# A rotation layer ahead of three transformer blocks: row first, halves of the partitions, column tiles, pairs

## What was changed

- The pivot row's matmul goes ahead of the column products in a step, and starts when the first of three row blocks is reflected (`q_a0`); the products with blocks 1 and 2 wait for the rest (`q_at`). VectorE multiplies the row by the sign as it reads it.
- Batches 0 to 3 lie in partitions 0 to 63 and batches 4 to 7 in 64 to 127. The products of the two halves are issued alternately, on separate row and column quadrants of TensorE; VectorE works on 128x256 in place of 64x512.
- A modulation step issues four products into column tiles at partitions 0, 32, 64 and 96: three steps for a layer in place of twelve.
- The Neumann series gets both triangles from one product and squares one power ahead.
- The apply takes batch p with batch p + 4, with transposes of the next pair issued between the products, straight from `x_sb`; the first pair's transposes stand in steps 58 and 59, and the first layer norm stands after the second pair.

```diff
-ADA_AT = (13, 28, 50)
+ADA_AT = (15, 24, 33)
+X_AT = (58, 59)
+HB = B // 2
 # VectorE, qr_step(j)
+                V.tensor_scalar(isg, ident[0:KC, jj], sgnh, None, ALU.mult)
-                    V.tensor_copy(row_q[:, rest], ps[0:KC, 7, rest])
+                    V.tensor_scalar(rs_q[:, rest], ps[0:KC, 7, rest], sgnh, None, ALU.mult)
...
-                link(V.tensor_tensor(nb, sgnh, nb2, ALU.mult))
...
+                reflect(0).then_inc(s["q_a0"], 1)
+                reflect(1)
+                dve.wait_ge(s["q_a0"], j + 1)
+                V.tensor_tensor(v_top[:, nxt], a_q[:, 0, nxt], below[:, nxt], ALU.mult).then_inc(s["q_m"], 1)
+                reflect(2).then_inc(s["q_at"], 1)
 # TensorE, qr_step(j)
-                pe.wait_ge(s["q_at"], j + 1)
+                if j:
+                    pe.wait_ge(s["q_a0"], j)
+                pe.matmul(ps[0:KC, 7, j:D], ident[0:KC, j:j + 1].broadcast_to((KC, KC)), a_q[:, 0, j:D], start=True, stop=True
+                          ).then_inc(s["q_r"], 1)
+                pe.wait_ge(s["q_m"], j + 1)
                 for k in range(KT):
+                    if j and k == 1:
+                        pe.wait_ge(s["q_at"], j)
                     last = pe.matmul(ps[0:KC, 6, j:D], v_q(k)[:, j:j + 1].broadcast_to((KC, KC)), a_q[:, k, j:D], ...)
                 last.then_inc(s["q_d"], 1)
-                pe.matmul(ps[0:KC, 7, j:D], ident[0:KC, j:j + 1].broadcast_to((KC, KC)), a_q[:, 0, j:D], ...)
 # TensorE, batches()
-                pe.matmul(ps[:, bank, 0:D], lhs[:, 0:P], rhs[:, 0:D], start=True, stop=True)
-                for b in range(1, B):
-                    bb = slice(b * D, (b + 1) * D)
-                    last = pe.matmul(ps[0:D, bank, bb], lhs[:, bb], rhs[:, bb], start=True, stop=True)
+                for c in range(HB):
+                    cc = slice(c * D, (c + 1) * D)
+                    for h in range(2):
+                        last = pe.matmul(ps[half(h), bank, cc], lhs[half(h), cc], rhs[half(h), cc], start=True, stop=True)
 # TensorE, modulation
-                        ins = pe.matmul(ps[0:B, 2, 0:ADA_PIECE], s_t[:, k, :], ada_w[:, k, q * ADA_PIECE:(q + 1) * ADA_PIECE], ...)
+                        for q in range(4):
+                            last = pe.matmul(ps[q * HP:q * HP + B, 2, 0:ADA_PIECE], s_t[:, k, :],
+                                             ada_w[:, k, q * ADA_PIECE:(q + 1) * ADA_PIECE], start=(k == 0), stop=(k == KT - 1))
 # TensorE, apply
+            for p in range(HB):
+                for k in range(KT):
+                    pe.wait_ge(s["z_xTo"], p * KT + k + 1)
+                    for u in range(2):
+                        last = pe.matmul(ps[half(u), L0_Z, 0:T], u_nat[:, k, :], l0_x[p % 2][:, k, u, :], ...)
+                last.then_inc(s["z_z"], 1)
+                if p + 1 < HB:
+                    x_transposes(p + 1, 0)
...
 # VectorE, first layer
-                    layer_norm(0, CT, units_a[l])
+                    for p in range(HB):
+                        rotated(p)
+                        if p == CB - 1:
+                            dve.wait_ge(s["z_x"], 2 * LT * CB)
+                            layer_norm(0, CT, units_a[l])
```

More of the change, by code:

```diff
@@ L51 @@
 SQUARES = SERIES + TAYLOR + 1
-ADA_AT = (13, 28, 50)
-assert SQUARES + SQUARINGS <= D and ADA_AT[-1] + 14 <= D
+ADA_AT = (15, 24, 33)
+ADA_OUT, ADA_TAILS, ADA_T = 3, 7, 8
+X_AT = (58, 59)
+HB = B // 2
+assert SQUARES + SQUARINGS < X_AT[0] and ADA_AT[-1] + ADA_T < D
 ADA_PIECE = 6 * C // 4
@@ L217, in build @@
[L217 to L228, removed]
+        lmask = early("lmask", D, D)[:]
+        nident = early("nident", D, D)[:]
+        rdl = early("rdl", D, D)[:]
@@ new lines, in build @@
+        rdu = early("rdu", D, D)[:]
+        rs_q = early("rs_q", KC, D)[:]
+        ex = early("ex", P, HB * D)[:]
+        ex_t = early("ex_t", P, HB * D)[:]
+        aup = at("aup", xn_at, [D, B * D])[:]
+        ant = at("ant", xn_at + B * D, [P, HB * D])[:]
+        l0_x = [at(f"l0_x{u}", z_at + u * 2 * KT * T, [KC, KT, 2, T])[:] for u in range(2)]
+        l0_z = at("l0_z", z_at + 4 * KT * T, [P, T])[:]
+        l0_zr = at("l0_zr", z_at + (4 * KT + 1) * T, [P, T])[:]
+        nsm = at("nsm", z_at + (4 * KT + 2) * T, [D, 8 * D])[:]
@@ new lines, in build @@
+        assert (4 * KT + 2) * T + 8 * D <= G * T + PSLOTS * 2 * LT * T
+        n_pow = [nsm[:, 2 * i * D:2 * (i + 1) * D] for i in range(2)]
+        pmt, vd1, tv1 = nsm[:, 4 * D:5 * D], nsm[:, 5 * D:6 * D], nsm[:, 6 * D:8 * D]
+        y0, sng, sgnh, isg, nb2, half_piv, tiny, rd, ry, rdd = [sc_small[:, i:i + 1] for i in range(10)]
+        e_small = gm[:, :, :, :].rearrange("p a b c -> p (a b c)")
+        nrow, cur, cur2, esc, eflag = [e_small[:, i * HB:(i + 1) * HB] for i in range(5)]
+        kcol, krec = e_small[:, 36:37], e_small[:, 37:38]
@@ L230, in build @@
+        nmx = e_small[0:HB, 40:42]
+        nrep = e_small[0:HB, 48:48 + P]
         ps = ctx.enter_context(nc.psum_tensor("ps", [P, 8, 512], F32))
@@ L235, in hps, with half @@
             return ps[0:KC, unit_k // 2, (unit_k % 2) * T:(unit_k % 2 + 1) * T]
-        def l0_ps(u, k):
-            return ps[0:KC, 6 * u + k // 2, (k % 2) * T:(k % 2 + 1) * T]
+        L0_X, L0_Z, L0_D = 3, 6, (0, 1, 2, 7)
+        def half(h):
+            return slice(h * D, (h + 1) * D)
         def v_q(k):
@@ L559, in _, with x_out @@
             act.wait_ge(s["c_fix"], 1)
+            def x_out(p, k):
+                act.wait_ge(s["z_xT"], p * KT + k + 1)
+                if p >= 2:
+                    act.wait_ge(s["z_z"], p - 1)
+                act.activation(l0_x[p % 2][:, k, :, :].rearrange("p u t -> p (u t)"), ps[0:KC, L0_X + k, :], ACT.Copy
+                               ).then_inc(s["z_xTo"], 1)
             for j in range(D):
@@ L567, in _ @@
                                    ).then_inc(s["e_wTo"], 1)
[L569 to L580, removed]
+                if j >= D - KT:
+                    x_out(0, j - (D - KT))
+            for p in range(HB):
+                for k in range(KT):
+                    if p == 0:
+                        continue
+                    if k == 1:
+                        act.wait_ge(s["z_zr"], p)
+                        act.activation(l0_zr, ps[:, L0_Z, T:2 * T], ACT.Copy).then_inc(s["z_zro"], 1)
+                    x_out(p, k)
+                act.wait_ge(s["z_z"], p + 1)
+                act.activation(l0_z, ps[:, L0_Z, 0:T], ACT.Copy).then_inc(s["z_zo"], 1)
+            act.wait_ge(s["z_zr"], HB)
+            act.activation(l0_zr, ps[:, L0_Z, T:2 * T], ACT.Copy).then_inc(s["z_zro"], 1)
             def modulate(l, phase, unit, idx, cb, buf, tiles=range(KM + 1)):
@@ L745, in _ @@
             V.memset(cmp_[:], 0.0).then_inc(s["c_fix"], 1)
-            for b in range(B):
-                last = V.tensor_copy(ident8[:, b * D:(b + 1) * D], ident[0:D, 0:D])
-            last.then_inc(s["c_fix"], 1)
+            for h in range(2):
+                for c in range(HB):
+                    V.tensor_copy(ident8[half(h), c * D:(c + 1) * D], ident[half(h), half(h)])
+            V.tensor_tensor(lmask, below[0:D, :], ident[0:D, 0:D], ALU.subtract)
+            V.tensor_scalar(nident, ident[0:D, 0:D], -1.0, None, ALU.mult).then_inc(s["c_fix"], 1)
             dve.sem_inc(s["t_xd"], 1)
@@ L849, in between @@
                     scaling((1,))
-                    for b in range(B):
-                        last = V.tensor_scalar(ant[:, b * D:(b + 1) * D], ant[:, b * D:(b + 1) * D], esc[:, b:b + 1], None, ALU.mult)
+                    for c in range(HB):
+                        last = V.tensor_scalar(ant[:, c * D:(c + 1) * D], ant[:, c * D:(c + 1) * D], esc[:, c:c + 1], None, ALU.mult)
                     link(last)
@@ L865, in between, with blocks @@
                     dve.wait_ge(s["x_sqo"], i + 1)
-                    link(V.tensor_scalar(emask[:], cur2, EXP_NORM, None, ALU.is_gt))
-                    mask = emask[:].unsqueeze(2).broadcast_to((D, B, D))
+                    link(V.tensor_scalar(emask[:], cur2, EXP_NORM * 2.0 ** i, None, ALU.is_gt))
+                    mask = emask[:].unsqueeze(2).broadcast_to((P, HB, D))
+                    def blocks(x):
+                        return x.rearrange("p (b d) -> p b d", b=HB)
                     dve.wait_ge(s["x_sq"], i * 2 + 2)
[L869 to L873, removed]
+                    V.copy_predicated(blocks(ex), mask, blocks(ps[:, 3, 0:HB * D]))
+                    V.copy_predicated(blocks(ex_t), mask, blocks(ps[:, 4, 0:HB * D])).then_inc(s["x_sqo"], 1)
+                if j == SQUARES + SQUARINGS:
+                    dve.wait_ge(s["x_sqo"], SQUARINGS + 1)
+                    V.tensor_tensor(ex, ex, ident8, ALU.subtract).then_inc(s["x_ex"], 1)
                 for l, at_ in enumerate(ADA_AT):
-                    if j - at_ in (3, 6, 9, 12):
-                        ada_piece(l, (j - at_) // KT - 1)
-                    if j - at_ == 12:
```

(171 more changed lines are left out.)

118 lines of the change are left out of this document (47 added, 71 removed).

## The program it belongs to

```python
def _L0_cond_ref(x, cond, P, W, b):          # P: 288 x 64, D = 64
    U, _ = jnp.linalg.qr(P)
    v = jax.nn.silu(cond) @ W.T + b          # 8 x 2016
    A = ...                                  # 8 antisymmetric 64 x 64 matrices from v
    R = expm(A)
    z = jnp.einsum('btn,nd->btd', x, U)
    z_rot = jnp.einsum('btd,bde->bte', z, R)
    return x + jnp.einsum('btd,nd->btn', z_rot - z, U)
# L1, L2, L3: mods = silu(cond) @ W_ada + b_ada (8 x 1728), then modulated
# layer norm, attention and MLP (L3: a mixture of 4 experts, top 2)
```

## Where the time went without the edit

| item | us |
|---|---|
| time, median of 3 runs | 2042.95 |
| profiled execution, own time | 2040.32 |
| its span | 2038.6 |
| first Householder square root starts | 5.61 |
| TensorE busy in the span | 1833.8 (90%) |
| VectorE busy in the span | 1212.1 (59%) |
| ScalarE busy in the span | 774.5 (38%) |

### Profiler output for the unedited kernel

How to read it: one execution, slowest core, us unless ns; L and a number is a source line. 1 busy time by engine, 2 the same in 40 slices (tenths; PEclk the granted TensorE clock), 3 DMA queues, 4 the chain that set the end, 5 groups by cost and what they waited for, 6 DMA issues and landing times. The chain is left out here.

```text
span 2038.6 us, 32967 instructions
## 1 busy us (share of the span) xinstructions
PE 1833.8 (90%) x13281; PEld 1480.5 (73%) x13281; DVE 1212.1 (59%) x3424; ACT 774.5 (38%) x1347; POOL 101.5 (5%) x98
## 2 busy tenths in 40 slices
PE   7788996779999799699998996899988999999998
PEld 4355873467777598567776886677767999999997
DVE  5675655447677465667765666567755454564434
ACT  2000000235545354254554442454544344553432
POOL 0300001200000100400001004000000000000000
PEclk9999999969999799799997997799998999999999
DMA  5110101100000000100001011000001112221100
GB/s 136 32 42 1 42 1 34 31 1 5 7 4 7 28 25 30 41 3 5 7 4 31 25 30 41 1 7 5 7 4 59 51 53 62 62 85 45 50 18 24
DMA packets 36119, 58.45 MB, mean 29 GB/s; under 512 B 4517, under 2 KB 30448, under 8 KB 35970
## 3 DMA queue, kind: packets, MB, share of 16 engines
q1 hardware_dynamic: 35970, 56.38, 9.9%
HBM read 53.78 MB, written 2.53 MB: 28 GB/s over the span
## 5 line engine op out<-in xcount | busy, mean ns | idle before, releaser
L1094 DVE TENSOR_TENSOR mid_l<-mid,mid_h 128x512 fp32r<-128x512 f32 x216 | 148.7, 692 | 274.1 <-ACT mid L697 273.3
L1031 DVE TENSOR_REDUCE nmax<-ps 128x4 f32<-128x1024 f32 x192 | 235.0, 1224 | 101.7 <-PE ps L1491 100.9
L696 ACT ACTIVATE mid_h<-ps 128x512 fp32r<-128x512 f32 x216 | 129.6, 600 | 393.4 <-PE ps L1396 393.4
L1644 PE MATMUL ps<-w_h,mid_h 128*128 128x288 f32 x864 | 258.4, 299 | 12.3 <-DVE mid_l L1094 9.8
L628 ACT ACTIVATE p_t<-ps 128x1024 f32<-128x1024 f32 x192 | 196.9, 1026 | 171.3 <-PE ps L1517 171.1
L1644 PE MATMUL ps<-w_h,mid_l 128*128 128x288 f32 x864 | 257.9, 299 | 0.0
L1644 PE MATMUL ps<-w_l,mid_h 128*128 128x288 f32 x864 | 257.6, 298 | 0.0
L1644 PEld LDWEIGHTS ps<-w_h,mid_h 128*128 128x128 f32 x864 | 165.2, 191 | 23.6 <-DVE mid_l L1094 14.5
L1644 PEld LDWEIGHTS ps<-w_l,mid_h 128*128 128x128 f32 x864 | 165.2, 191 | 8.8
L1644 PEld LDWEIGHTS ps<-w_h,mid_l 128*128 128x128 f32 x864 | 164.8, 191 | 0.0
L1517 PE MATMUL ps<-q_r,k_r 32*128 32x256 f32 x768 | 131.8, 339 | 24.9 <-ACT p_t L628 22.6
(11 more groups left out here) (285 smaller groups left out, 3666.8 us busy)
## 6 DMA issues: line engine op xcount, KB each, us to landing
stage<-in_L_cond_w_dram SPq DMA_DIRECT2D x36, 576.0 KB
stage<-in_L_cond_w_dram SPq DMA_DIRECT2D x36, 144.0 KB
gate_a<-mods_scratch SPq DMA_DIRECT2D x24, 144.0 KB, 3.1
gate<-mods_scratch SPq DMA_DIRECT2D x24, 144.0 KB, 3.6
x_sb<-in_x_dram SPq DMA_DIRECT2D x1, 2304.0 KB, 24.2
stage<-in_L_cond_W_fc_dram SPq DMA_DIRECT2D x4, 576.0 KB
out_dram<-x_sb SPq DMA_DIRECT2D x4, 576.0 KB, 4.2
w_nat<-in_L_cond_W_dram SPq DMA_DIRECT2D x4, 567.0 KB
```

Of the source, the lines that this page charges most:

```text
L696: act.activation(mid_h[:, m % RING, :], ps[:, 2 + m % 2, :], ACT.Gelu_apprx_tanh)
L1031: V.tensor_reduce(nmax[:, :, 2 * p:2 * p + 2, ONE].rearrange("p l i -> p i l"), ps[:, MAXIMA:MAXIMA + 2, :].rearrange("p i (l t) -> p i l ...
L1094: V.tensor_tensor(mid_l[:, m % RING, :], mid32[:, m % RING, :], mid_h[:, m % RING, :], ALU.subtract).then_inc(s["m_lo"], 1)
L1644: last = pe.matmul(ps[:, 4 + i, 0:C], x[:, m % RING, cols], y[slot][:, m, :], start=(m == 0 and j == 0), stop=(m == FT - 1 and j == 2))
```

## Measured

Run time went down by 5.7%.

The changed kernel takes 1925.01 us (median of 4 runs, 1924.63 to 1925.57) against 2041.93 us for the kernel before; the ratio is 0.9429, 95% interval 0.9413 to 0.9445. The profiled execution has a span of 1922.8 us where it was 2038.6.

What follows compares the result with a forecast made beforehand. The serial stretch before the first modulated unit bounds the kernel, each step by chain or TensorE. Loop 94 us plus stretch after it 24 made 118 us, taken as 114 for in-order queues: 1929 us, range 1902 to 1960.

Steps and rivals of the forecast that it cites:

- the loop: The 64 serial steps: stage savings of about 14, 6, 26, 42 and the last steps' 6 us, 94 us together.
- modulation: Taylor and squaring steps: most of the 36 modulation products of 1.61 us, which lengthened these steps, leave the path.
- the last steps: Steps of the loop after the squarings: 6 us saved.
- Row first: Each step: sign operations under column products, first product over last reflections, one link gone; 0.7 us, half in first 14.
- The steps before the Taylor part: Loop steps 0 to 18 save about 14 us, steps 18 to 24 about 6 us.
- Taylor steps: Taylor part of the step loop: 26 us saved.
- Squarings: Squaring steps with their modulation save 42 us: halves overlap, squarings take 2 us, chain binds again near 3.9 us.
- After the loop: 340.87 to 410.30 us loses about 24: series 6; pipelined pairs, prepared transposes and layer norm under last pairs 18.
- the slower case: Halves and column tiles serialise, earlier waits stall each step: 1 us more per step, about 2060 us; slower 0.02.

## Review

### Why the prediction was right

The forecast was 1929 us (1902 to 1960); 1925.0 us was measured. It named the serial stretch ahead of the first attention as what bounds the time, and the chain of a step and TensorE's queue as its two limits. That held: the stretch lost 117.5 us and the span 115.8. The sum of 118 us was right almost to the microsecond, and that is luck: the loop gave 90 us where 94 were forecast and the stretch after it 28 where 24 were, and within the loop terms were off both ways.

**The main cause.** A step takes the longer of VectorE's chain and TensorE's queue, and the change shortened the queue until the chain binds nearly everywhere: squaring steps fell from 5.63 us, with TensorE busy 24.5 of 25 us (250 to 275 us), to 3.36 us, close to the 3.31 us of a step with no other work. Three things did it in the loop. The largest that a single reversal shows is the modulation. With its products given out again one to a step, each piece waiting until VectorE had read the one before, the kernel took 1961.3 us, 36.3 more; without that wait it took 1932.2. So 24 us (nine waits in the trace) to 29 us (the difference of the runs) hung on a wait, and the rest on the number of steps with a product. Then the halves of the partitions: 16 records of a squaring took 1.12 us in place of 1.91, and with the products of one half issued ahead of the other's, in place of alternately, the kernel took 1934.2 us, 9.2 more. The early start of the pivot row gave 13 to 15 us. The stretch after the loop gave 28 us, by the trace.

**The step that failed in part: modulation.** The prediction priced it as 36 products of 1.61 us that lengthen Taylor and squaring steps. The trace before has another cost: TensorE idle nine times, 24.4 us in all, for VectorE's read of a finished piece. VectorE reads it at the end of a step, behind its own chain; TensorE holds the next step's column products behind the waiting product, so for that step chain and queue stand one after the other. Column tiles took that wait away as well, since four pieces need no reuse of the same partitions. The prediction had the gain and not its cause. The same waits explain the last steps, forecast at 6 us saved and measured at 8.1: two of the nine stood there, in steps of 6.02 and 5.92 us.

**Row first.** It was put at 0.7 us a step through three causes: the sign operations under the column products, the first product under the last reflections, one link gone. The plain step went from 3.88 to 3.31 us, 0.57. The first cause, standing alone, gained nothing that can be told from noise: with only the row put first in the old kernel the time stayed at 2039.1 us against 2041.4, as the row pushes the column products back by 0.35 us. In the changed kernel a row that is first but waits for the last reflection took 1938.1 us, and a row put last 1940.1, against 1925.0. The row must run while VectorE still reflects.

**The steps before the Taylor part: 14 and 6 us forecast, 11.4 and 3.4 measured.** The 6 us were for the norms, steps 18 to 24. One step of them took 6.95 us in the changed kernel, the one before it 3.50: two VectorE operations on 96x1 took 1.33 and 1.26 us in it, each beside a GpSimd subtraction of 1.3 us, where they take 0.21 and 0.15 elsewhere. The forecast had no term for that. Why steps 0 to 18 gave less stays open.

**Taylor steps: 26 us forecast, 18 measured.** Two waits for the next layer's modulation weights, 2.5 and 2.8 us, are new: the layers follow each other after nine steps, and the load is issued only after the layer before has been stored (97.26 us, with the product waiting until 109.12). Steps that also read pieces take 3.8 us where 3.4 was possible.

**Squarings: 42 us forecast, 49 measured.** The two squarings of a step held TensorE for 4.0 us before (254.87 to 258.88), were put at 2 us and measured so, from the first record at 211.15 to the row at 213.12. The forecast kept them at 3.9 us a step; they took 3.36, as VectorE's masked copies fit under the next step's products. One of the nine waits fell in this stretch too.

**After the loop: 24 us forecast, 27.8 measured.** The series gave 4.0 and not 6, partly since a 64x64 VectorE operation in it took 2.55 us beside a GpSimd subtraction of 2.61 us; pairs and layer norm gave 23.8 and not 18. A pair takes 4.8 us in place of 9.1. The clock has no part in that, as both kernels reached its upper level in the first pair (last section): U's product with x took 2.80 us in the old second pair and 1.51 in the new, its two halves in separate column tiles. The first pair went from 13.3 to 7.9 us; in the old one VectorE's two copies of x, which the change drops, took 3.41 us beside a GpSimd subtraction of 2.70 us, where the next pair's took 0.83.

What stays by subtraction only: about 40 us of the loop's 90 (less 36 for the modulation and 13 to 15 for the row) go to the halves' placement and VectorE's narrower operations together; issuing the halves in turn gave back 9.2 us of it. No run put all eight matrices back on one half, so whether the halves or the modulation are worth more is not shown.

**The forecast's price for the slower case does not add up.** It put 1 us more in each step, over what is saved, at 2060 us; over 64 steps that is 2107 us. Nothing hung on it: halves and column tiles overlap.

### What to carry to other kernels

Before pricing extra matmuls in a queue by their length, look at what they wait for: a wait for an evacuation in the middle of an in-order queue can cost more than the product (2.7 us on average here, for a product of 1.6), and a second place to write (a column tile, another bank) removes it. Moving an operation ahead of another in a queue that both must pass gained nothing by itself here; it paid because the operation could start earlier, which needs a finer signal from whoever feeds it. Small matrices in separate quadrants overlap if work for both is near in the queue, and after that the chain through the other engines is the limit, so forecast a step as the longer of the two.

### What the hardware showed beside this

**The same products at half the time.** In the apply of the changed kernel, the twelve records of U's product with x take 2.83 us in the first pair and 1.51 us from the second on. The kernel before does the same, with 4.67 us in its first pair and 2.80 in the second. The changed kernel first, then the old one:

```profile
266.87 2.83 PE L1442 MATMUL ps<-l_x,u_nat 96*64 96x256 f32 x12 [0.45 <-DVE u_nat L960]
...
274.77 1.51 PE L1442 MATMUL ps<-l_x,u_nat 96*64 96x256 f32 x12
```

```profile
365.30 4.67 PE L1376 MATMUL ps<-l_x,u_nat 96*64 96x256 f32 x12
...
376.25 2.80 PE L1376 MATMUL ps<-l_x,u_nat 96*64 96x256 f32 x12 [0.36 <-ACT l_x L573]
```

In both, TensorE was busy without a gap before its products turned fast, from 266.87 us on and from 363.85 us on. The second and third pair of the old kernel then left it idle for a sixth of the time and kept the fast products. The view by stretches (TensorE's busy time and count in the second column; the granted clock stands third from the end), first of the changed kernel, then of the old one:

```profile
266.80:269.80 3.00, 2.94 (x13) 1.41 (x14) 0.01 (x1) 0.06 (x1) 2.72 (x3) 1.00 0.41 127
274.70:279.50 4.80, 4.80 (x38) 2.87 (x36) 1.58 (x5) 2.40 (x5) 0.00 (x0) 1.00 0.00 0
```

```profile
374.90:384.00 9.10, 7.64 (x39) 4.85 (x37) 2.98 (x12) 3.25 (x10) 0.00 (x0) 1.00 0.00 0
```

The granted clock reads 1.00 in all three, for slow and fast products alike. The changed kernel with twelve modulation steps to a layer, and no wait for the piece before, shows how to read it: its stretches, and the 16 records of a squaring in them.

```profile
140.00:160.00 20.00, 20.00 (x131) 11.94 (x130) 15.78 (x97) 1.29 (x5) 0.00 (x0) 1.00 0.00 1
160.00:170.00 10.00, 10.00 (x72) 5.84 (x70) 7.85 (x45) 0.51 (x2) 0.00 (x0) 1.00 0.01 2
...
200.00:206.00 6.00, 6.00 (x70) 4.41 (x68) 4.78 (x28) 0.26 (x1) 0.00 (x0) 0.50 0.00 1
...
212.00:218.00 6.00, 4.93 (x80) 3.16 (x76) 5.64 (x35) 0.26 (x1) 0.00 (x0) 1.00 0.01 3
```

```profile
166.35 1.12 PE L1299 MATMUL ps<-ex,ex_t 64*64 64x64 f32 x16
...
170.68 0.68 PE L1299 MATMUL ps<-ex,ex_t 64*64 64x64 f32 x16
...
204.43 1.12 PE L1299 MATMUL ps<-ex,ex_t 64*64 64x64 f32 x16
...
211.75 0.68 PE L1299 MATMUL ps<-ex,ex_t 64*64 64x64 f32 x16 [0.35 <-DVE ex_t L904]
```

A squaring takes 1.12 us at a granted clock of 0.50 (204.43), the lower level of 1.2 GHz, and 0.68 us once the clock reads 1.00 again (2.4 GHz). Yet it takes 1.12 us also at 166.35, where the column reads 1.00. The trace holds no entry of the clock ahead of that: its first one is the change to 1.00, at 170.0 us in this run, at 273.7 in the changed kernel and at 369.1 in the old one, each where the products turn fast. So the 1.00 at the head of these traces, the old kernel's up to 350 us too, is not a measurement: by the durations the whole step loop of both kernels ran at the lower level (a squaring's 16 records take 1.91 us throughout in the old one, 1.06 to 1.12 in the changed one). The Trainium skill, in "TensorE: Matmul & The Clock Gate", Part 1, says that the array rests at 1.2 GHz and goes to 2.4 GHz under sustained work; the rise after an unbroken busy stretch agrees with it. But busy time in the profile did not suffice in every run: with the halves issued in turn TensorE was busy in all of the 30 us from 190 to 220 us, and its records kept the slow 318 ns.

**A VectorE operation held up beside GpSimd.** In the series after the loop, a 64x64 VectorE operation takes as long as the GpSimd subtraction beside it:

```profile
253.70 2.61 POOL L518 TENSOR_TENSOR w_l<-stage,w_h 128x1152 fp32r<-128x1152 f32 x1
253.81 2.55 DVE L926 TENSOR_SCALAR rdu<-smask,sc_small 64x64 f32<-64x64 f32 x1
```

Both end at about 256.3 us, and TensorE's first product of the series waited 2.79 us meanwhile. This is part of why the series gave 4 us and not 6. "SBUF — State Buffer" of the Trainium skill, in the section on SBUF's two separate sides, says that GpSimd shares one pair of ports with VectorE's operations in a two-port mode or with two inputs in SBUF, under an exclusive lock for the whole of an instruction; the two ends falling together agree with that. The old kernel met it too, for less in its series (a 64x64 operation of 1.30 us at 358.17) and for more in its first pair (the copies of 3.41 us at 360.39); the change now releases that GpSimd work at the end of the last step, right at the head of the series.
